# Added TensorE products in the waits of an attention and mixture-of-experts kernel

### What does this kernel compute?

```python
# x: (16, 512, 128)
x = x + LN(attn(LN(x)))
x = x + LN(ffn(LN(x)))

# attn: 16 heads of 8
q, k, v = split(x @ w_qkv.T + b_qkv)
q = silu(q); k = softmax(k, over tokens)
out = LN(q @ (k.T @ v), g, b)                  # by heads
gate = sigmoid((x @ w_g1.T + b_g1) @ w_g2.T + b_g2)
return (out * gate) @ w_out.T + b_out

# ffn: 8 experts, top 2, capacity 1280
xg = xf[dispatch]                              # the tokens of each expert
eout = (silu(xg @ rg) * (xg @ ru)) @ rd        # 128 -> 512 -> 128
routed = scatter_add(eout * weight)
shared = (silu(x @ sg) * (x @ su)) @ sd        # 128 -> 1024 -> 128
return shared + routed
```

### What does the change do?

A helper `keep_busy` multiplies a tile of ones by itself (bfloat16, 128 rows, 512 columns) into `gate_ps`. It is called at seven places of the attention block: 20 times ahead of the first transposes, and 2 to 5 times at five places of steps -1 to 2, and 4 times behind the last step. Six products of the identity (float32, 128 columns) stand ahead of the experts' first transposes. Nothing reads their results. In the steps, `first(k)` holds in step `k` alone.

```diff
+                def keep_busy(times):
+                    for _ in range(times):
+                        mm(gate_ps[:, :], onesb[:, :], onesb[:, :].rearrange("p (o h) -> p o h", o=1)
+                           .broadcast_to([P, J, P]), start=True, stop=True)
...
                     if live(0):
                         queries(i)
+                    if first(0) or first(1) or first(2):
+                        keep_busy(4)
...
                         gating(i)
                         turn_exp(i)
+                    if first(0) or first(1):
+                        keep_busy(2)
...
+                    if first(-1):
+                        pe.wait_ge(S["setup_dve"], 1)
+                        keep_busy(20)
+                    if first(0):
+                        keep_busy(3)
+                    if first(1):
+                        keep_busy(3)
                     if live(-1):
                         turn_xn(i + 1)
                     if first(-1):
                         gate_weights()
+                        keep_busy(5)
...
                 pe.wait_ge(S["ident"], 9)
                 steps(pe.Fori, step)
+                keep_busy(4)
...
                 M = E // 2
+                for _ in range(6):
+                    mm(y_ps[0][:, 0:P], ident[:, :], ident[:, :], start=True, stop=True)
                 x_in_t(0, 0, False)
                 pair(0, True, False)
```

### What did one profiled run look like?

One profiled execution on the slowest core, in us unless ns is written; L12 is line 12 of the kernel. 1 busy time (PEld: TensorE's weight loads), 2 busy tenths in 40 slices (PEclk: granted clock), 3 DMA queues, 4 the chain that ended last, 5 costly groups with the idle time before them and its releaser, 6 DMA issues.

```text
span 685.8 us, 14163 instructions
## 1 busy us (share of the span) xinstructions
PE 624.2 (91%) x3300; PEld 504.2 (74%) x3300; DVE 550.1 (80%) x1902; ACT 477.5 (70%) x1177; POOL 421.5 (61%) x378
## 2 busy tenths in 40 slices
PE   2879999999999999975599999999999899999990
PEld 2657888888888888753488888888888677777760
DVE  4569999999999988885187878777876499999993
ACT  3778998999999999642276666666666466666661
POOL 3455888888888888878115767676767533333331
PEclk9989999999999999998599999999999999999996
DMA  6811222222224000100213331332110222222221
GB/s 197 336 47 59 80 79 78 77 77 77 77 72 183 10 8 10 37 23 3 87 31 110 101 98 59 108 107 90 64 38 32 86 101 79 85 88 92 92 92 46
DMA packets 30053, 55.16 MB, mean 80 GB/s; under 512 B 6396, under 2 KB 13708, under 8 KB 30012
## 3 DMA queue, kind: packets, MB, share of 16 engines
q1 hardware_dynamic: 23356, 44.13, 19.2%
q0 software_dynamic: 6656, 10.57, 4.4%
HBM read 26.17 MB, written 31.78 MB: 84 GB/s over the span
## 4 chain that ended last, share of the span: by engine, by line
PE 38%; DVE 4%; issue 4%; ACT 2%; POOL 2%; DVEq 1%; DMA 0%; POOLq 0%; ACTq 0%
PE bank L1997 8%; PE bank L1998 8%; PE bank L1999 8%; PE bank L2064 3%; PE bank L2066 3%; PE bank L2065 3%; DVE z L1912 2%; PE bank L1992 1%; PE bank L2032 1%; DVE hid L1883 1%; ACT t_squares L1706 1%; POOL routed_y L1447 1%; DVE z L1902 1%; ACT y_t L1680 1%; PE bank L2093 0%
## 5 line engine op out<-in xcount | busy, mean ns | idle before, releaser
L417 POOL DMA_INDIRECT slot_x<-a_wide,a_slot_now x128 | 135.6, 1059 | 33.1 <-issue 30.9
L1447 POOL DMA_INDIRECT routed_y<-y_rows,dest x80 | 90.6, 1132 | 22.5 <-issue 17.9
L1627 ACT ACTIVATE gated<-bank 128x512 f32<-128x512 f32 (+1 forms) x96 | 50.6, 527 | 60.0 <-PE bank L1999 58.3
L1811 DVE TENSOR_TENSOR hid<-gated,bank 128x512 f32<-128x512 f32 (+1 forms) x96 | 57.1, 595 | 40.7 <-PE bank L1999 30.7
L1744 POOL TENSOR_TENSOR h_lo<-hid,h_hi 128x512 fp32r<-128x512 f32 (+1 forms) x32 | 32.6, 1017 | 66.0 <-ACT h_hi L1634 62.9
L1997 PE MATMUL bank<-xf_hi,xf_lo 128*128 128x512 f32 (+1 forms) x192 | 71.2, 371 | 1.4 <-DVE xf_lo L1802 1.4
L1771 POOL TENSOR_TENSOR h_lo<-hid,h_hi 128x512 fp32r<-128x512 f32 x24 | 33.6, 1398 | 63.3 <-ACT h_hi L1680 63.3
L1998 PE MATMUL bank<-xf_lo,xf_hi 128*128 128x512 f32 (+1 forms) x192 | 69.0, 359 | 0.0
L1999 PE MATMUL bank<-xf_hi 128*128 128x512 f32 (+1 forms) x192 | 68.9, 359 | 0.0
L1687 ACT ACTIVATE gated<-bank 128x512 f32<-128x512 f32 x64 | 37.9, 592 | 38.1 <-PE bank L2066 37.9
L1141 PE MATMUL bank<-xf_hi,s_lo 128*128 (+1 forms) x128 | 56.2, 439 | 2.8 <-DVE a_wide L1024 1.9
(11 more groups left out here) (219 smaller groups left out, 1980.3 us busy)
## 6 DMA issues: line engine op xcount, KB each, us to landing
routed_y<-shared SPq DMA_DIRECT2D x16, 512.0 KB
routed<-routed_y SPq DMA_DIRECT2D x16, 512.0 KB, 3.4
slot_x<-a_wide SPq DMA_DIRECT2D x10, 524.0 KB, 5.9
xg<-slot_x SPq DMA_DIRECT2D x16, 262.0 KB, 2.7
res<-x SPq DMA_DIRECT2D x16, 256.0 KB, 2.9
out<-fin SPq DMA_DIRECT2D x16, 256.0 KB, 2.0
slot_x<-a_wide,a_slot_now POOLq DMA_INDIRECT x128
raw<-rg SPq DMA_DIRECT2D x8, 256.0 KB, 3.2
```

What stands on the lines that cost most here:

```text
L417: g.indirect_dma_start(out=slot_x, out_offset=bass.IndirectOffsetOnAxis(ap=slot_now[q][:, c:c + 1], axis=0), in_=row_of(xf[q], c % J), in_ ...
L1447: g.indirect_dma_start(out=routed_y, out_offset=bass.IndirectOffsetOnAxis(ap=dest[k][:, j:j + 1], axis=0), in_=y_rows[k % 2][:, j * H:(j + ...
L1811: v.tensor_tensor(hid[c % 2][:, 0:n], gated[c % 2][:, 0:n], up_ps[c % 2][:, 0:n], ALU.mult).then_inc(R["r_hid"], 1)
```

### What were the times without the change?

| | |
|---|---|
| median of 3 runs | 687.69 us |
| the profiled execution's own time | 687.56 us |
| span of its trace | 685.8 us |
| TensorE / VectorE / ScalarE / GpSimd busy | 91% / 80% / 70% / 61% |
| first work of TensorE | 10.69 us |
| granted TensorE clock, 30 to 35 us, 40 to 50 us | 0.66, 0.83 |
| granted TensorE clock, 320 to 330, 330 to 340, 340 to 345 us | 0.59, 0.50, 0.78 |
| TensorE busy in 300 to 320, 320 to 330, 330 to 335 us | 14.86, 3.54, 0.77 us |

### What was predicted before the run?

The prediction took TensorE as the bound from 60 to 280 us, with half-clock TensorE chains ahead of it. From 687.7 us it took 4.5 us (start) and 0.6 us (change of stages): 682.6 us, range 679.5 to 686.2 us.

### Did it help?

Faster: a run takes 0.63% less time than it did.

The changed kernel takes 682.85 us (median of 20 runs, 678.50 to 686.01) against 687.61 us of the kernel before (20 runs, 685.67 to 688.45). The ratio is 0.9937, with a 95% interval of 0.9923 to 0.9951. The profiled execution took 684.65 us, with a span of 682.9 us, against 687.56 and 685.8 us.

The account below looks back on a forecast made before the run.

Parts of the forecast that it names:

- that of the change of stages (0.6 us): Change of stages: earlier clock rise gives back 1.5 to 2 us, about 1.0 us lost; net gain 0.6 us.
- That of the start (4.5 us): Attention's first steps: about 3 us saved in step 0, about 0.75 us each in steps 1 and 2.
- TensorE is the limit from 60 us on, so an earlier start carries through: Attention, 60 to 280 us: TensorE has no idle time, so ending sooner before it should move everything behind it.
- 2.4 GHz by the first transposes at 10.69 us: Ahead of step 0: 20 added products from about 4 us, at most 8.6 us, raise the clock by then.
- Step 0 saves 3 us, the start 4.5 us: Step 0's chain saves about 3 us at full clock; with steps 1 and 2 the start saves 4.5 us.
- The added products fit the waits: Four products per step (0.85 us) fit the 1.28 us wait ahead of `turn_output`, saving about 0.75 us in steps 1 and 2.
- TensorE's later end moves the meeting of the engines by 1.0 us: Change of stages: four products move TensorE's end back 1.7 us, past ScalarE's 330.25 us, losing about 1.0 us.
- An earlier rise gives back 1.5 to 2 us: Change of stages: the clock, rising only at 342.2 us before, rises some microseconds sooner and gives back 1.5 to 2 us.

### Why the forecast held, and which of its steps did not

**The cause of the measured outcome.** The time fell from 687.61 to 682.85 us because TensorE runs at 2.4 instead of 1.2 GHz in two places: in the attention's first steps and at the experts' first products. With the start's products alone the kernel took 682.84 us, with those at the change of stages alone 684.17 us, against 686.54 us of the kernel before beside them. The forecast was 682.6 us, from 679.5 to 686.2 us. The mechanism was right: the added products raised the clock earlier in both places. That the total is close is in part luck. Of its two terms, that of the change of stages (0.6 us) was far too small: those products alone brought 2.4 us (1.6 to 3.6 us by the interval). That of the start (4.5 us) did not come at all in the profiled execution; alone it brought 3.7 us (2.2 to 4.9 us).

**"TensorE is the limit from 60 us on, so an earlier start carries through": held.** With the start's products alone ScalarE's exp of step 3 came 5.08 us earlier (55.06 against 60.14 us), and the experts' weights were split 4.69 us earlier (326.91 against 331.60 us). The lead is not quite safe, though: in the profiled execution of the whole change 0.93 us at 60 us had shrunk to 0.07 us at the change of stages. TensorE stood 0.37 us behind VectorE ahead of a product at 97.96 us, where the kernel before had no wait between 60 and 280 us. In the attention's last steps, where TensorE waits on GpSimd (5.42 us in front of one product, 5.39 us before), one of GpSimd's scatters took 1.55 instead of 1.28 us.

**"2.4 GHz by the first transposes at 10.69 us": held.** The 20 products took 6.52 us from 4.00 us on, where 8.6 us was the bound, and the transposes behind them took 0.66 instead of 1.09 us. The Trainium skill, "TensorE: Matmul & The Clock Gate", Part 1, states that the throttled state is the default and that activity releases it; by that rule work without a reader serves as well as any other, and the trace agrees: the transposes at 10.61 us follow on nothing but such products, and took the 0.66 us of full clock.

**"Step 0 saves 3 us, the start 4.5 us": the step that failed in the profiled execution.** The forecast summed TensorE's savings along the chain and did not ask what else had to be there by then. VectorE came to the centring of the shared expert's third weight before its DMA had landed and waited 2.28 us. It was about 1.1 us early, and the load was late as well: 8.7 us from issue to landing, against 7.0 us in the kernel before and 7.3 us in the execution with the start's products alone, where the wait was 0.89 us and harmless. Then its four-column product took 2.23 us beside a 2.65 us subtraction of GpSimd, where it takes 0.14 us alone. TensorE stood 3.51 us, fell back to 1.2 GHz, and its next transposes began 0.83 us later than before (25.03 against 24.20 us). With that weight loaded first, no wait was left, the exp of step 1 came 3.40 us earlier than before, and the median was 680.39 us with all runs within 680.04 to 682.26 us; the same order without the added products gave 686.97 us. So in the profiled execution that load took the start's gain away. Where nothing is waited for, step 0 is worth 3.40 us against the profiled kernel before, and 2.48 us against another execution without products at the start (exp of step 1 at 29.83 us): the 3 us forecast lie between. The two groups of times of the changed kernel (678.50 to 681.75, and 683.94 to 686.01 us) fit this cause, and so does their distance: the exp of step 3 stood at 59.21 us with the wait and at 55.10 us without. That each run of the upper group had this wait was not seen, as only one such execution was profiled, and six runs without the wait do not exclude that the upper group comes from elsewhere. Nor is the start the same in every execution of a kernel without its products: the exp of step 3 stood at 60.14, 60.22 and 58.51 us in three of them, and the forecast was reckoned from the first.

The Trainium skill, "GPSIMD Engine Reference", 1. Specifications, says that GpSimd shares its SBUF interfaces with VectorE and contends with VectorE's instructions that have two SBUF inputs. By that rule the product of `a_mv` and `a_rs` can be held up and a copy out of PSUM can't. The traces agree: 2.23 against 0.14 us for the first, which ended at 22.14 us with the subtraction (22.12 us); and with the start's products alone the copy `a_a_t` took 0.29 us at 19.68 us, in the midst of such a subtraction (19.45 to 21.80 us).

**"The added products fit the waits": held in steps 1 and 2, not in step 0.** Four products after the queries shortened the wait ahead of the attention's output transposes in step 1 from 1.28 to 0.56 us and added none. The clock no longer fell in either step (1.00 from 30 to 50 us), and with the start's products alone the lead at ScalarE's exp grew from 3.44 us in step 1 to 4.26 and 5.08 us in steps 2 and 3: 0.82 us a step, where 0.75 us was forecast. (Against two other executions without products at the start, the two steps together gained 0.93 and 1.68 us, where 1.5 us was forecast.) But the three ahead of the turn of the next batch ran at 1.2 GHz in the profiled execution, 1.49 us from 23.75 us on, while `xn` was ready at 22.22 + 1.65 = 23.87 us. They delayed what they were to speed up by 1.1 us.

**"TensorE's later end moves the meeting of the engines by 1.0 us": wrong.** The trace has the last of the four end at 331.25 us, and ScalarE went on at 331.53 us against 331.60 us. The forecast took the later of TensorE's and ScalarE's ends as what decides, and left GpSimd out. The release came 1.35 us behind ScalarE's own end in both executions, but 2.03 us behind it with the third weight loaded first. What all eight profiled executions share is the distance from the end of GpSimd's last scatter, 3.04 to 3.07 us: 328.48 to 331.53 us after, 328.55 to 331.60 us before, 324.16 to 327.20 us with that weight first. So by these rows the meeting hangs on GpSimd, and TensorE's later end hid within those 3 us. What fills them, and how late TensorE may end before it costs, was not tried.

**"An earlier rise gives back 1.5 to 2 us": too small.** From ScalarE's split of the experts' weights to the first product that reads `h_hi` (the high half of the experts' hidden values) it was 345.31 - 331.60 = 13.71 us before and 342.40 - 331.53 = 10.87 us after: 2.84 us. The forecast let the clock rise somewhere within the experts' first products; it was up at 334.28 us, ahead of all of them. So the change of stages was worth 2.8 us in the traces, 2.4 us in the median with its products alone (684.17 against 686.54 us), and not 0.6 us. With the start's products alone the median fell by 3.7 us, where 4.5 us was forecast. The two together brought 4.8 us, less than their sum of 6.1 us. That the forecast of 5.1 us lies so near is luck: what it had too little at the change of stages made up for what it had too much elsewhere.

### What carries over to other kernels?

Products without a reader pay where TensorE idles in front of a chain that it bounds itself, when they end before the awaited data come. Look at each place for two things: what the other engines need from DMA by the earlier instant, and whether the filler can run at half clock and overrun its wait. A gain that shows in only half of the executions can come from a race between a load and an engine. Here loading that weight ahead of the other two took the wait away, and moving the work on the engine made the kernel slower. And profile the kernel before more than once: with no product added there, the start differed by 1.6 us between executions, a third of the gain. Where all engines meet, look for the engine that comes last before pricing a later end of another; here the rows point to GpSimd.

### What did the runs show of the hardware that was not expected?

- A VectorE product of four columns took 2.23 us next to a GpSimd subtraction of 128x1024 (2.65 us), against 0.14 us alone. Next to another such subtraction (2.35 us, with the start's products alone) a 128x128 VectorE operation on two SBUF tiles took 1.02 us against 0.29 us alone, and a copy of 128x128 out of PSUM stayed at 0.29 us. The two that were slow ended with the subtraction: 22.14 against 22.12 us, and 21.95 against 21.80 us.
- The second block began 3.04 to 3.07 us behind the end of GpSimd's last scatter in all eight profiled executions, while the distance from ScalarE's last end was 1.34 to 2.03 us and that from TensorE's 0.28 to 1.99 us.
- With no added product in the start, the clock did not always rise at the same instant: the second product of the gate took 0.63 us in the kernel before (at 17.79 us) and 0.39 us with the products at the change of stages alone (at 17.54 us).
- At the change of stages the instant of the clock's rise is not fixed by the program: with TensorE idle until the gathered rows came it rose 10.6 us behind the split of the weights in the kernel before, and 8.3 us behind it with the start's products alone. With the products at the change of stages too and the shared expert's third weight loaded first, it was up at the experts' first product, and from about 333.3 to 336.5 us products of 512 columns took 0.63 us again. From the split of the weights to the first product that reads `h_hi` it was 12.51 us there, against 10.87 us in the whole change: that fall cost 1.6 us:

```profile
333.10 0.59 PE L2017 MATMUL bank<-xf_lo,xf_hi 128*128 128x512 f32 x1
333.49 0.63 PE L2018 MATMUL bank<-xf_hi 128*128 128x512 f32 x1
333.92 1.06 PE L2011 MATMUL bank<-ident,xg 128*128 128x128 f32 x4
...
336.48 0.43 PE L2017 MATMUL bank<-xf_lo,xf_hi 128*128 128x512 f32 x1
336.74 0.39 PE L2018 MATMUL bank<-xf_hi 128*128 128x512 f32 x1
```
